# First attention of a macaron block: projections as plain fp32 products instead of three products of rounded parts

## The chip, the cores and the metric

The kernel runs on one core of a Trainium2 chip. The time is what the device takes for one launch, in microseconds. Before the change three runs took 2413.13, 2422.92 and 2428.72 us; the median, 2422.92 us, is the figure that the change is held against. The profiled execution took 2426.56 us, and the span from its first to its last instruction is 2424.6 us.

## What is computed

The reference is six layers in a row on 16 sequences of 256 tokens of width 128, all in float32, each with a layer norm ahead of it and a residual add behind:

```
x = x + 0.5 * moe0(layernorm(x))       # 8 experts, 2 chosen
x = x + attention0(layernorm(x))       # the change is in this one
x = x + 0.5 * moe0(layernorm(x))
x = x + 0.5 * moe1(layernorm(x))       # 160 experts, 8 chosen
x = x + attention1(layernorm(x))
x = x + 0.5 * moe1(layernorm(x))

attention0(h):                         # 16 heads
  q, k = h @ Wq.T, h @ Wk.T            # 16 features a head: 256 columns each
  v = h @ Wv.T                         # 64 a head: 1024 columns
  s = q.k / 4                          # for each head, causal
  a = 1 + s + s*s/2                    # a second-order Taylor exponential
  y = (a @ v) / (sum(a) + eps)
  return y @ Wo.T
```

## The kernel before, in words

All layers run in one program, whose order each engine has written out by hand: TensorE (PE), VectorE (DVE), ScalarE (ACT), GpSimd (POOL), and SyncE (SP) for transfers. Nothing is planned at build time; an engine works its list in order and waits on semaphores. The change lies in the first attention, which runs from about 209 to 718 us.

There the work goes by batch (one sequence, 256 tokens, `b` or `nb`), and within a batch by pairs of heads (`p`, 0 to 7). For a pair PE computes the scores of the next pair (`score`, L1143 and L1144), then weighs the values by this pair's scores (`weigh`, L1160). ACT squares the scores (L1263), DVE masks them (`mask`, L1362) and divides the weighed values by their sums (`divide`, L1376 and L1380). PE's `weigh` waits for the masks of its own pair and for the division two pairs back.

The tokens of a batch are prepared two batches ahead, in gaps of that order. `turn` (at p = 4) transposes the normed tokens, ACT copies them out of PSUM (`copy_turned`, L1282), `project` (at p = 6, L1185) computes q and k into PSUM's `left` and `right`. ACT and DVE then split q and k into three bf16 parts (L1288, L1369, L1293; the third by POOL, L1352), which go through DRAM (`bounce`) into rows from which the scores are made. `values` (L1193) computes v for the next batch in four pieces of 512 columns, at p = 1, 3, 4 and 5. `output` (L1201, at p = 2) multiplies the batch before by Wo, and `turn_duo` (L1168) transposes finished heads for it. At the stage's start the first two batches are prepared with nothing to hide them.

Before, `project` and `values` compute each product as three: weights and tokens are both split into a part rounded to the chip's fp32r type (`a_upper`, `hb_upper`) and what is left (`a_lower`, `hb_lower`), and upper by upper, lower by upper and upper by lower are summed in PSUM. The weights are split once, by ACT (L1302) and DVE (L1403); the tokens of each batch by ACT (L1282) and DVE (`lower_tokens`, L1386, at p = 5). The trace leaves digits out of names: `a_upper` is `a0_upper`.

Of the kernel before, what the change touches and what calls it, by code (L numbers as in the profile page):

```python
# [14 lines left out]
ALU = mybir.AluOpType  # L15
ACT = mybir.ActivationFunctionType
# [3 lines left out]
F32R = mybir.dt.float32r  # L20

P = 128
# [29 lines left out]
PAIRS0 = H0 // 2  # L52
DUOS0 = PAIRS0 // 2
V0W = E0 + 1
PROJ0 = H0 * (2 * F0 + E0)


PRODUCTS = [(i, j) for i in range(3) for j in range(3 - i)]
# [85 lines left out]
def build(nc, a, out):  # L144
    with ExitStack() as ctx:
# [70 lines left out]

        space, within = region()
        with space:
            a0_w = within("a0_w", [P, PROJ0])
            a0_wo = within("a0_wo", [P, PAIRS0, D])  # L220
        pick1 = sb("pick1", [P, HALF_TILES, EXPERTS])

# [2 lines left out]
        with space:  # L225
            half_T = within("half_T", [P, HALF_TILES * P])
            mask1 = within("mask1", [P, HALF_TILES, EXPERTS], BF16)
            junk1 = within("junk1", [P, 4, EXPERTS])
        space, within = region()
        with space:  # L230
            a0_upper, a0_lower = within("a0_upper", [P, PROJ0], F32R), within("a0_lower", [P, PROJ0], F32R)
        hnT = sb("hnT", [P, TILES * P])

        score1 = sb("score1", [P, HALF_TILES, EXPERTS])
# [9 lines left out]

        space, at = region()
        with space:
            hb_upper, hb_lower = at("hb_upper", [P, 2, SEQ], F32R), at("hb_lower", [P, 2, SEQ], F32R)
            qk_parts = at("qk_parts", [P, 2, 3, 2 * SEQ], BF16)
            qk_rest = at("qk_rest", [P, 2, 2 * SEQ])
            q_rows = at("q_rows", [ROWS, 2, H0, SEQ], BF16)  # L250
            k_rows = at("k_rows", [ROWS, 2, H0, SEQ], BF16)
            v0 = at("v0", [P, 2, 2, H0, V0W])
            score0 = at("score0", [P, RING0, SEQ + P])
            y_tok = at("y_tok", [P, 4, SEQ])
            y0_T = at("y0_T", [P, PAIRS0, SEQ])
            den0 = at("den0", [P, 2, 4])
            rec0 = at("rec0", [P, 2, 4])
# [46 lines left out]
        def stage_sems(stage, names):  # L304
            return {n: sem(f"{stage}_{n}") for n in names.split()}
# [1 line left out]
        M0 = stage_sems("moe0", "xn turned hnT hnlower logits logit sigmoid picked rooted weights wT wTcopy "  # L307
                                "stored0 stored1 stored2 stored3 load0 load1 load2 load3 gates0 gates1 gates2 gates3 "
                                "wupper wlower up gated squared hupper plower vlower down oT oturned added")
        A0 = stage_sems("attn0", "xn turned hb hblower wupper qproj kproj first rest second third bounced stacked vproj v scored squared masked weighed den rec "  # L310
                                "normed yturned yT projected added")
        A1 = stage_sems("attn1", "xn turned hb product weights qk first rest second third bounced stacked0 stacked1 vp v scored least exp tp pt "
                                "weighed yT turned2 added vset")
# [9 lines left out]

        consts = [(ident[:], a["ident"]), (moe0_router[:], a["moe0_router"]), (moe0_bias[:], a["moe0_bias"].partition_broadcast(P)),
                  (moe1_router[:], a["moe1_router"]), (moe1_bias[:], a["moe1_bias"].partition_broadcast(P)),
                  (a0_w[:, 0:H0 * F0], a["a0_wq"]), (a0_w[:, H0 * F0:2 * H0 * F0], a["a0_wk"]),
                  (a0_w[:, 2 * H0 * F0:], a["a0_wv"]),
                  (a0_wo[:], a["a0_wo"].rearrange("(c p) d -> p c d", p=P)), (causal[:], a["causal"]),
                  (a1_u[:], a["a1_u"]), (a1_v[:], a["a1_v"]), (a1_block[:], a["a1_block"]), (a1_bqk[:], a["a1_bqk"]),
                  (a1_bv[:], a["a1_bv"].partition_broadcast(P)),  # L330
# [803 lines left out]
        def attn0_tensor(pe, s, b0, b1):  # L1134
# [41 lines left out]
                last.then_inc(s["turned"], 1)  # L1176

            def project(nb):
                pe.wait_ge(s["hblower"], nb + 1)
                for k, (dst, done) in enumerate(((left, "qproj"), (right, "kproj"))):  # L1180
                    for g in range(2):
                        own = slice(k * H0 * F0 + g * P, k * H0 * F0 + (g + 1) * P)
                        products = ((a0_upper, hb_upper), (a0_upper, hb_lower), (a0_lower, hb_upper))
                        for n, (w, hb) in enumerate(products):
                            last = nc.tensor.matmul(dst[:, g * SEQ:(g + 1) * SEQ], w[:, own], hb[:, nb % 2, :],  # L1185
                                                    start=(n == 0), stop=(n == 2))
                    last.then_inc(s[done], 1)

            def values(nb, k):
                jt, c = k % 2, k // 2  # L1190
                own = slice(2 * H0 * F0 + c * 512, 2 * H0 * F0 + (c + 1) * 512)
                for n, (hb, w) in enumerate(((hb_upper, a0_upper), (hb_lower, a0_upper), (hb_upper, a0_lower))):
                    last = nc.tensor.matmul((right, left)[c][:], hb[:, nb % 2, jt * P:(jt + 1) * P], w[:, own],  # L1193
                                            start=(n == 0), stop=(n == 2))
                last.then_inc(s["vproj"], 1)

            def output(b):
                pe.wait_ge(s["yT"], b * DUOS0 + DUOS0)
# [58 lines left out]
        def attn0_scalar(act, s, b0, b1):  # L1257
# [21 lines left out]
            def copy_turned(nb):  # L1279
                act.wait_ge(s["turned"], nb + 1)  # L1280
                after(act, s["vproj"], 4 * nb - 4)
                nc.scalar.activation(hb_upper[:, nb % 2, :], right[:, 0:SEQ], ACT.Copy).then_inc(s["hb"], 1)  # L1282

            def first_parts(nb):
                after(act, s["bounced"], 32 * nb)
# [13 lines left out]
                src = (right, left)[c][:].rearrange("p (h e) -> p h e", e=E0)  # L1299
                nc.scalar.activation(v0[:, nb % 2, jt, 8 * c:8 * c + 8, 0:E0], src, ACT.Copy).then_inc(s["v"], 1)  # L1300

            nc.scalar.activation(a0_upper[:], a0_w[:], ACT.Copy).then_inc(s["wupper"], 1)  # L1302
            for nb in (b0, b0 + 1):
                copy_turned(nb)
                first_parts(nb)
# [49 lines left out]
        def attn0_vector(c, s, b0, b1):  # L1355
            dve = c.eng
            vals, left, right = bank[2:4], bank[6], bank[7]

            def mask(b, h):
                dve.wait_ge(s["squared"], b * H0 + h + 1)  # L1360
                w = score0[:, h % RING0, :]
                nc.vector.scalar_tensor_tensor(w, w, 1.0, causal[:], ALU.add, ALU.mult).then_inc(s["masked"], 1)  # L1362

            def split_rest(nb):

                after(dve, s["third"], 2 * nb)
                for c, src in enumerate((left, right)):
                    dve.wait_ge(s["first"], 2 * nb + c + 1)
                    nc.vector.tensor_tensor(qk_rest[:, c, :], src[:], qk_parts[:, c, 0, :], ALU.subtract)\  # L1369
                        .then_inc(s["rest"], 1)  # L1370

            def divide(b, p):
                n = b * PAIRS0 + p
                dve.wait_ge(s["den"], n + 1)
                after(dve, s["normed"], n - 1)
                nc.vector.reciprocal(rec0[:, p % 2, :], den0[:, p % 2, :]).then_inc(s["rec"], 1)  # L1376
                dve.wait_ge(s["rec"], n + 1)
                after(dve, s["yturned"], b * DUOS0 + p // 2 - 1)
                src = vals[p % 2][:, 0:4 * V0W].rearrange("p (q w) -> p q w", w=V0W)
                nc.vector.tensor_tensor(y_tok[:, p % 4, :].rearrange("p (q e) -> p q e", e=E0), src[:, :, 0:E0],  # L1380
                                        rec0[:, p % 2, :].unsqueeze(2).broadcast_to([P, 4, E0]), ALU.mult)\
                    .then_inc(s["normed"], 1)

            def lower_tokens(nb):
                dve.wait_ge(s["hb"], nb + 1)
                nc.vector.tensor_tensor(hb_lower[:, nb % 2, :], right[:, 0:SEQ], hb_upper[:, nb % 2, :], ALU.subtract)\  # L1386
                    .then_inc(s["hblower"], 1)

            def add(b):
                dve.wait_ge(s["projected"], b + 1)  # L1390
                xb = x[:, 2 * b:2 * b + 2, :]
                nc.vector.tensor_tensor(xb, left[:, 0:SEQ].rearrange("p (j d) -> p j d", d=D), xb, ALU.add)\
                    .then_inc(s["added"], 1)

            def stats(b):
                dve.wait_ge(s["added"], b + 1)
                tile_stats(2 * b, 2)

            c.link(nc.vector.memset(v0[:, :, :, :, E0:V0W], 1.0))
            norm_tokens(dve, s, b0)  # L1400
            norm_tokens(dve, s, b0 + 1)
            dve.wait_ge(s["wupper"], 1)
            c.link(nc.vector.tensor_tensor(a0_lower[:], a0_w[:], a0_upper[:], ALU.subtract))  # L1403
            lower_tokens(b0)
            split_rest(b0)
            lower_tokens(b0 + 1)
            split_rest(b0 + 1)
            for e in range(2):
                mask(b0, e)
            for b in range(b0, b1):  # L1410
                for p in range(PAIRS0):
                    for h in (2 * p + 2, 2 * p + 3):
                        if h < H0:
                            mask(b, h)
                        elif b + 1 < b1:
                            mask(b + 1, h - H0)
                    if p:
                        divide(b, p - 1)
                    elif b > b0:
                        divide(b - 1, PAIRS0 - 1)  # L1420
                    if p == 1 and b + 2 < b1:
                        norm_tokens(dve, s, b + 2)
                    if p == 3 and b > b0:
                        add(b - 1)
                    if p == 5 and b > b0:
                        stats(b - 1)
                    if p == 5 and b + 2 < b1:
                        lower_tokens(b + 2)
                    if p == 6 and b + 2 < b1:
                        split_rest(b + 2)  # L1430
            divide(b1 - 1, PAIRS0 - 1)
            add(b1 - 1)
            stats(b1 - 1)
# [566 lines left out]
```

## Time and profile before

| what | value |
|---|---|
| median of three runs | 2422.92 us |
| the profiled execution | 2426.56 us, span 2424.6 us |
| TensorE (PE) busy, whole span | 1615.3 us (67%), 12646 matmuls |
| VectorE, ScalarE, GpSimd busy | 1600.4, 879.9 and 1149.2 us |
| granted TensorE clock, mean over the span | 0.799 of full speed |
| chain of waits that ended last, by engine | PE 43%, DVE 23%, POOL 11%, issue 9%, DMA 5% |
| PE busy in the stage, 300 to 360 us | 54.74 of 60 us, at clock 0.86 |
| DVE and ACT busy in the same 60 us | 32.19 and 30.27 us |

A row of the timeline gives the start of an instruction (or of several merged ones, `x12`) and how long the profiler shows it, then engine, line, operation, and output from inputs. Matmuls are pipelined: one is shown for longer than it holds the engine, so what a matmul costs is read from its start to the start of the next. An fp32 product that the code writes as one call stands in the trace as two weight loads and two matmuls; an fp32r product as one of each. A bracket at a row's end is the time that the engine sat idle just before, and who ended it. The granted clock is 1.00 at 2.4 GHz and 0.50 at 1.2 GHz; a mean between them tells how the stretch was split.

### The profile page before, as it was taken

What the parts mean: (1) busy time and instruction counts of PE and PEld (TensorE: products, weight loads), DVE (VectorE), ACT (ScalarE), POOL (GpSimd) and SP (SyncE); (2) the same over time, 40 slices, a digit from 0 to 9 for tenths busy, and PEclk for the clock granted to TensorE, in tenths of its full rate; (3) what the DMA queues carried; (4) which work ended last, traced back from release to release, by engine and by line L of the source; (5) the groups of instructions that cost most, each with busy time, mean ns of one, the idle gap of its engine ahead of it and who ended that gap; (6) DMA issues with size and microseconds to landing.
All of it is one profiled execution on the core that took longest, in us unless ns stands there. A gap on an engine that the chain in (4) does not pass through costs nothing.

```text
span 2424.6 us, 42680 instructions
## 1 busy us (share of the span) xinstructions
PE 1615.3 (67%) x12646; PEld 1342.0 (55%) x12646; DVE 1600.4 (66%) x5151; ACT 879.9 (36%) x1814; POOL 1149.2 (47%) x1159
## 2 busy tenths in 40 slices
PE   4685999999988783467767766754766776677000
PEld 3564888888876562356656654542545665566000
DVE  5474555555546779657777767877986776777333
ACT  3574555555536552112212116733761221211000
POOL 1342000000003257777557637737754763764576
PEclk9896888888977887778887778876987887877555
DMA  8863777787824341489989846613446997987222
GB/s 325 229 146 55 149 129 136 137 136 130 137 47 122 92 120 63 139 265 321 293 267 290 267 161 131 123 27 94 131 124 177 319 312 247 297 267 234 88 58 55
DMA packets 363820, 414.72 MB, mean 171 GB/s; under 512 B 49668, under 2 KB 298440, under 8 KB 363592
## 3 DMA queue, kind: packets, MB, share of 16 engines
q1 hardware_dynamic: 281576, 323.85, 50.7%
q0 software_dynamic: 32768, 67.17, 9.4%
q10 hardware_dynamic: 49248, 20.99, 3.4%
q8 instruction: 103, 1.69, 0.3%
q14 instruction: 125, 1.02, 0.2%
HBM read 237.49 MB, written 174.33 MB: 170 GB/s over the span
## 4 chain that ended last, share of the span: by engine, by line
PE 43%; DVE 23%; POOL 11%; issue 9%; DMA 5%; ACT 4%; SPq 2%; DVEq 2%; ACTq 1%; POOLq 0%
PE bank L1160 8%; POOL slots_in L1094 5%; PE bank L970 5%; POOL yr L1108 5%; PE bank L958 5%; PE bank L982 4%; DVE ysum L1045 3%; DVE junk L834 3%; PE bank L1201 3%; PE bank L1193 2%; DVE score L1063 2%; DVE yg L1080 2%; DVEq L896 2%; DVE yr L1044 2%; PE bank L1168 1%
## 5 line engine op out<-in xcount | busy, mean ns | idle before, releaser
L1094 POOL DMA_INDIRECT slots_in<-xn_all,into x512 | 499.8, 976 | 296.2 <-issue 174.1
L1108 POOL DMA_INDIRECT yr<-slots_out,row x432 | 420.8, 974 | 280.6 <-issue 124.5
L958 PE MATMUL bank<-ident,xg 128*128 128x128 f32 x1152 | 197.9, 328 | 241.2 <-DVE half_T L1056 166.0
L958 PEld LDWEIGHTS bank<-ident,xg 128*128 128x128 f32 x1152 | 156.6, 167 | 263.9 <-issue 223.2
L1362 DVE SCALAR_TENSOR_TENSOR score<-score,causal 128x384 f32<-128x384 f32 x256 | 146.8, 615 | 219.0 <-ACT score L1263 219.0
L1005 ACT ACTIVATE half_T<-bank 128x512 f32<-128x512 f32 x144 | 86.0, 597 | 560.0 <-PE bank L958 388.9
L1080 DVE COPY yg<-bank 128x512 f32<-128x512 f32 x288 | 184.6, 684 | 155.6 <-PE bank L982 147.7
L1160 PE MATMUL bank<-v,score 128*128 128x65 f32 x1536 | 223.3, 302 | 39.5 <-DVE y_tok L1380 39.2
L1352 POOL TENSOR_TENSOR qk_parts<-qk_rest,qk_parts 128x512 bf16<-128x512 f32 x32 | 40.7, 1293 | 416.1 <-ACT qk_parts L1293 416.1
L1160 PEld LDWEIGHTS bank<-v,score 128*128 128x128 f32 x1536 | 211.1, 218 | 48.2 <-DVE score L1362 35.0
L970 PE MATMUL bank<-half_T,score 128*64 128x128 f32 x2304 | 207.0, 337 | 0.0
L982 PE MATMUL bank<-wd,score 64*128 64x128 f32 x2304 | 191.9, 314 | 0.0
L970 PEld LDWEIGHTS bank<-half_T,score 128*64 128x64 f32 x2304 | 165.2, 172 | 32.5 <-issue 32.2
L982 PEld LDWEIGHTS bank<-wd,score 64*128 64x128 f32 x2304 | 164.6, 217 | 30.5 <-issue 30.5
L834 DVE SCALAR_TENSOR_TENSOR junk<-place,pick 128x160 f32<-128x160 f32 x512 | 165.1, 382 | 0.0
L1063 DVE COPY score<-up_all 128x64 f32 x1152 | 143.3, 222 | 13.1 <-issue 12.9
L1044 DVE TENSOR_TENSOR yr<-yr,gate 128x1024 f32<-128x1024 f32 x54 | 66.0, 1222 | 108.4 <-DMA yr<-slots_out,row 108.4
L1263 ACT ACTIVATE score<-bank 128x384 f32<-128x384 f32 x256 | 111.3, 491 | 64.6 <-PE bank L1144 64.5
L1056 DVE COPY half_T<-bank 128x512 f32<-128x512 f32 x144 | 98.5, 684 | 52.6 <-PE bank L958 50.6
L656 DVE SCALAR_TENSOR_TENSOR xn<-bank,spread 128x512 f32<-128x512 f32 x128 | 88.2, 691 | 66.9 <-ACT h_gated L595 27.4
L1570 ACT ACTIVATE prob<-bank,least 128x256 f32<-128x256 f32 x256 | 109.1, 490 | 49.4 <-DVE least L1661 48.9
L1010 ACT ACTIVATE score<-bank 128x512 f32<-128x512 f32 x144 | 85.7, 595 | 88.6 <-PE bank L970 82.6
(205 smaller groups left out, 3491.8 us busy)
## 6 DMA issues: line engine op xcount, KB each, us to landing
xg<-slots_in SPq DMA_DIRECT2D x144, 512.0 KB
slots_out<-yg SPq DMA_DIRECT2D x144, 512.0 KB
spread<-roots SPq DMA_DIRECT2D x32, 1024.0 KB, 8.8
slots_in<-fill SPq DMA_DIRECT2D x16, 1536.0 KB, 5.5
slots_in<-fill SPq DMA_DIRECT2D x6, 3072.0 KB, 26.4
wd<-in_moe_experts ACTq DMA_DIRECT2D x576, 32.0 KB
wd<-in_moe_experts SPq DMA_DIRECT2D x576, 32.0 KB
bounce<-qk_parts SPq DMA_DIRECT2D x32, 384.0 KB, 2.8
```

The lines of the kernel that those rows point to most:

```text
L834: c.add(nc.vector.scalar_tensor_tensor(junk1[:, k % 4, :], place1[:, t, :], place8[:, half, at:at + 1], pick1[:, t, :], ALU.is_equal, ALU. ...
L958: last = nc.tensor.transpose(bank[j // QUAD][:, (j % QUAD) * P:(j % QUAD + 1) * P], xg[:, G % 4, j * D:(j + 1) * D], ident[:])
L970: last = nc.tensor.matmul(bank[2 + G % 2][e * INTER:(e + 1) * INTER, (j // 2) * P:(j // 2 + 1) * P], wu[:, G % 3, j, :], xgT[:, G % 2, j * ...
L982: last = nc.tensor.matmul(bank[4 + 2 * (G % 2) + e][:, (j // 2) * P:(j // 2 + 1) * P], hidT[rows, G % 2, (j // 2) * P:(j // 2 + 1) * P], w ...
L1044: c.link(nc.vector.tensor_tensor(rows, rows, gates, ALU.mult))
L1063: last = nc.vector.tensor_copy(wu[:, G % 3, tile, :], up_all[:, bass.ds(places[tile], INTER)])
L1080: nc.vector.tensor_copy(own[:, e], bank[4 + 2 * (G % 2) + e][:].rearrange("p (k d) -> p k d", d=D))\
L1094: nc.gpsimd.indirect_dma_start(slots_in, bass.IndirectOffsetOnAxis(into8[:, half, at:at + 1], 0), xn_all[:, own_tiles(r) + t, :], None).th ...
L1108: nc.gpsimd.indirect_dma_start(gathered_rows(u)[:, k, :], None, slots_out[half], bass.IndirectOffsetOnAxis(row8[:, half, at:at + 1], 0))\
L1160: last = nc.tensor.matmul(dst, w[:, at:at + P], v0[:, b % 2, j, h, :], start=(j == 0), stop=(j == i))
L1263: nc.scalar.activation(score0[:, h % RING0, :], scores[h % 2][:, 0:SEQ + P], ACT.Square, bias=1.0, scale=F0 ** -0.5).then_inc(s["squared"], 1)
L1362: nc.vector.scalar_tensor_tensor(w, w, 1.0, causal[:], ALU.add, ALU.mult).then_inc(s["masked"], 1)
```

## The change

The split into upper and lower parts goes away. The weights stay as loaded (three tiles `a0_wq`, `a0_wk`, `a0_wv` in place of one), the transposed tokens are copied to `hb_T` in float32, and `project` and `values` make one fp32 call for each three before. `project` waits for ACT's copy of the tokens instead of DVE's lower part. ACT's one pass over the weights, DVE's one pass over them and its pass over each batch's tokens are gone, with their semaphores. No other instruction changes, and none changes its place in an engine's order.

```diff
-            a0_w = within("a0_w", [P, PROJ0])
+            a0_wq, a0_wk = within("a0_wq", [P, H0 * F0]), within("a0_wk", [P, H0 * F0])
+            a0_wv = within("a0_wv", [P, H0 * E0])
...
-            a0_upper, a0_lower = within("a0_upper", [P, PROJ0], F32R), within("a0_lower", [P, PROJ0], F32R)
...
-            hb_upper, hb_lower = at("hb_upper", [P, 2, SEQ], F32R), at("hb_lower", [P, 2, SEQ], F32R)
+            hb_T = at("hb_T", [P, 2, SEQ])
...
             def project(nb):
-                pe.wait_ge(s["hblower"], nb + 1)
-                for k, (dst, done) in enumerate(((left, "qproj"), (right, "kproj"))):
+                pe.wait_ge(s["hb"], nb + 1)
+                for w, dst, done in ((a0_wq, left, "qproj"), (a0_wk, right, "kproj")):
                     for g in range(2):
-                        own = slice(k * H0 * F0 + g * P, k * H0 * F0 + (g + 1) * P)
-                        products = ((a0_upper, hb_upper), (a0_upper, hb_lower), (a0_lower, hb_upper))
-                        for n, (w, hb) in enumerate(products):
-                            last = nc.tensor.matmul(dst[:, g * SEQ:(g + 1) * SEQ], w[:, own], hb[:, nb % 2, :],
-                                                    start=(n == 0), stop=(n == 2))
+                        last = nc.tensor.matmul(dst[:, g * SEQ:(g + 1) * SEQ], w[:, g * P:(g + 1) * P], hb_T[:, nb % 2, :],
+                                                start=True, stop=True)
                     last.then_inc(s[done], 1)
 
             def values(nb, k):
                 jt, c = k % 2, k // 2
-                own = slice(2 * H0 * F0 + c * 512, 2 * H0 * F0 + (c + 1) * 512)
-                for n, (hb, w) in enumerate(((hb_upper, a0_upper), (hb_lower, a0_upper), (hb_upper, a0_lower))):
-                    last = nc.tensor.matmul((right, left)[c][:], hb[:, nb % 2, jt * P:(jt + 1) * P], w[:, own],
-                                            start=(n == 0), stop=(n == 2))
-                last.then_inc(s["vproj"], 1)
+                nc.tensor.matmul((right, left)[c][:], hb_T[:, nb % 2, jt * P:(jt + 1) * P], a0_wv[:, c * 512:(c + 1) * 512],
+                                 start=True, stop=True).then_inc(s["vproj"], 1)
...
-                nc.scalar.activation(hb_upper[:, nb % 2, :], right[:, 0:SEQ], ACT.Copy).then_inc(s["hb"], 1)
+                nc.scalar.activation(hb_T[:, nb % 2, :], right[:, 0:SEQ], ACT.Copy).then_inc(s["hb"], 1)
...
-            nc.scalar.activation(a0_upper[:], a0_w[:], ACT.Copy).then_inc(s["wupper"], 1)
...
-            def lower_tokens(nb):
-                dve.wait_ge(s["hb"], nb + 1)
-                nc.vector.tensor_tensor(hb_lower[:, nb % 2, :], right[:, 0:SEQ], hb_upper[:, nb % 2, :], ALU.subtract)\
-                    .then_inc(s["hblower"], 1)
...
-            dve.wait_ge(s["wupper"], 1)
-            c.link(nc.vector.tensor_tensor(a0_lower[:], a0_w[:], a0_upper[:], ALU.subtract))
-            lower_tokens(b0)
             split_rest(b0)
-            lower_tokens(b0 + 1)
             split_rest(b0 + 1)
...
-                    if p == 5 and b + 2 < b1:
-                        lower_tokens(b + 2)
```

## Rows read from the trace of the kernel before

**Rows 1.** Windows view: three of thirteen batches, their sum, and 3.7 us behind a turn.
```profile
core 0: us, PE busy (x) PEld busy (x) DVE busy (x) ACT busy (x) POOL busy (x), PEclk, DMA share, GB/s
...
294.50:325.90 31.40, 28.77 (x205) 26.45 (x204) 16.13 (x41) 15.62 (x37) 2.58 (x2) 0.84 0.80 147
325.90:355.50 29.60, 26.97 (x204) 24.61 (x204) 16.09 (x41) 15.62 (x37) 2.58 (x2) 0.88 0.74 118
355.50:383.50 28.00, 25.37 (x203) 23.12 (x203) 16.01 (x41) 15.62 (x37) 2.58 (x2) 0.94 0.77 112
...
sum 383.50, PE 349.34 PEld 319.35 DVE 209.26 ACT 202.99 POOL 33.56; mean PE 26.87 PEld 24.57 DVE 16.10 ACT 15.61 POOL 2.58
...
453.20:456.90 3.70, 3.70 (x18) 3.20 (x17) 1.50 (x6) 0.86 (x2) 0.00 (x0) 0.55 0.64 140
```

**Rows 2.** Waits view, 239 to 700 us: who waited for whom, total, times, longest.
```profile
PE bank L1160 <- DVE y_tok L1380: 37.5, 29, 2.1
...
PE bank L1143 <- DMA k_rows<-bounce: 5.5, 1, 5.5
```

**Rows 3.** Timeline, all engines, where one batch passes into the next: start, length.
```profile
448.50 1.14 ACT L1293 ACTIVATE qk_parts<-qk_rest 128x512 bf16<-128x512 f32 x2
...
448.84 1.52 PE L1160 MATMUL bank<-v,score 128*128 128x65 f32 x12 [0.53 <-DVE y_tok L1380]
...
450.05 2.14 DVE L1362 SCALAR_TENSOR_TENSOR score<-score,causal 128x384 f32<-128x384 f32 x2 [1.36 <-ACT score L1263]
...
452.89 0.63 PE L1160 MATMUL bank<-v,score 128*128 128x65 f32 x4 [2.09 <-DVE y_tok L1380]
```

**Rows 4.** Timeline of PE at full clock: one value product, then one projection.
```profile
375.45 0.48 PE L1193 MATMUL bank<-a_upper,hb_upper 128*128 128x512 f32 x1
375.77 0.39 PE L1193 MATMUL bank<-a_upper,hb_lower 128*128 128x512 f32 x1
376.00 0.40 PE L1193 MATMUL bank<-a_lower,hb_upper 128*128 128x512 f32 x1
376.24 0.28 PE L1143 MATMUL bank<-q_rows,k_rows 96*128 96x256 bf16 x1
...
444.17 0.37 PE L1185 MATMUL bank<-hb_upper,a_upper 128*128 128x256 f32 x1
...
445.68 0.28 PE L1143 MATMUL bank<-q_rows,k_rows 96*128 96x256 bf16 x1
```

**Rows 5.** Timeline of other fp32 products; then two lines' durations, min/median/max ns.
```profile
1470.74 1.03 PE L1494 MATMUL bank<-hb_T,a_w 128*128 128x256 f32 x4
1471.61 0.38 PE L1458 MATMUL bank<-k_rows,q_rows 96*128 96x256 bf16 x2
...
1444.97 2.07 PE L1494 MATMUL bank<-hb_T,a_w 128*128 128x256 f32 x4 [0.47 <-ACT hb_T L1587]
...
L1193 PE MATMUL bank<-a_upper,hb_lower x64: 387/398/632, 225.5 to 674.6; 128*128 128x512 f32 x64
...
L861 PE MATMUL bank<-half_T,shared_w x8: 1061/1061/1113, 865.2 to 867.8; 128*64 128x512 f32 x8
```

**Rows 6.** Timeline of the stage's start, all engines.
```profile
210.60 0.38 ACT L1282 ACTIVATE hb_upper<-bank 128x256 fp32r<-128x256 f32 x1 [1.62 <-PE bank L1175]
...
211.12 1.75 DVE L1403 TENSOR_TENSOR a_lower<-a_w,a_upper 128x1536 fp32r<-128x1536 f32 x1
212.91 0.42 DVE L1386 TENSOR_TENSOR hb_lower<-bank,hb_upper 128x256 fp32r<-128x256 f32 x1
...
213.39 0.58 PE L1185 MATMUL bank<-hb_upper,a_upper 128*128 128x256 f32 x1 [2.82 <-DVE hb_lower L1386]
...
239.15 0.40 PE L1143 MATMUL bank<-q_rows,k_rows 96*128 96x256 bf16 x1 [5.55 <-DMA k_rows<-bounce]
```

**Rows 7.** Groups by line and shape, 239 to 700 us: count | busy, mean ns.
```profile
L1193 PE MATMUL bank<-a_upper,hb_upper 128*128 128x512 f32 x60 | 33.5, 559 | 0.0
...
L1185 PE MATMUL bank<-hb_upper,a_upper 128*128 128x256 f32 x56 | 17.0, 304 | 0.0
```

More of the change, by code:

```diff
@@ L54 @@
 V0W = E0 + 1
-PROJ0 = H0 * (2 * F0 + E0)
 PRODUCTS = [(i, j) for i in range(3) for j in range(3 - i)]
@@ L228, in build @@
             junk1 = within("junk1", [P, 4, EXPERTS])
-        space, within = region()
-        with space:
-            a0_upper, a0_lower = within("a0_upper", [P, PROJ0], F32R), within("a0_lower", [P, PROJ0], F32R)
         hnT = sb("hnT", [P, TILES * P])
@@ L309, in build @@
                                 "wupper wlower up gated squared hupper plower vlower down oT oturned added")
-        A0 = stage_sems("attn0", "xn turned hb hblower wupper qproj kproj first rest second third bounced stacked vproj v scored squared masked weighed den rec "
+        A0 = stage_sems("attn0", "xn turned hb qproj kproj first rest second third bounced stacked vproj v scored squared masked weighed den rec "
                                 "normed yturned yT projected added")
@@ L325, in build @@
                   (moe1_router[:], a["moe1_router"]), (moe1_bias[:], a["moe1_bias"].partition_broadcast(P)),
-                  (a0_w[:, 0:H0 * F0], a["a0_wq"]), (a0_w[:, H0 * F0:2 * H0 * F0], a["a0_wk"]),
-                  (a0_w[:, 2 * H0 * F0:], a["a0_wv"]),
+                  (a0_wq[:], a["a0_wq"]), (a0_wk[:], a["a0_wk"]), (a0_wv[:], a["a0_wv"]),
                   (a0_wo[:], a["a0_wo"].rearrange("(c p) d -> p c d", p=P)), (causal[:], a["causal"]),
```

## The prediction

> **What bounds the stage now.** I began with the busy table: over the whole span no engine is above 67%, so the average decides nothing, and I went to the stage that the change touches. The windows view, cut into batches, gives thirteen of them in a steady state, 383.5 us together or 29.5 us each [rows 1]. PE shows work in 26.9 us of each, DVE in 16.1, ACT in 15.6: PE sets the pace, with some 2.6 us of waiting in each batch. Where it waits stands in the waits view and the timeline: almost all at the turn from one batch to the next, 0.53 and then 2.09 us ahead of a `weigh`, for DVE's division [rows 2, 3]. That division is late because ACT made the second parts of q and k first (448.50, 1.14 us) and the two masks behind it took 2.14 us.
>
> The batches differ in length: 28.0, 29.6 and 31.4 us, with the same DVE, ACT and POOL work [rows 1]. The granted clock tells why: 0.94, 0.88 and 0.84. Length times clock is 26.3, 26.0 and 26.4 us, so a batch is one amount of full-speed time, plus half of what it spends at 1.2 GHz. That half-speed time is twice (1 - clock) times the length: 3.4, 7.1 and 10.0 us. The fall follows the turn, where PE has waited; just behind it a stretch has 0.55 [rows 1, 3].
>
> **The change part by part.** *What a product costs on PE.* At full clock the three products of one value piece start at 375.45, 375.77 and 376.00, and the next work at 376.24: 0.79 us, of which 0.09 is a longer gap behind the first. A projection of q and k, twelve products of 256 columns, takes 444.17 to 445.68, 1.51 us [rows 4]. So one fp32r product passes in about 0.23 us for 512 columns, 0.12 for 256.
>
> An fp32 call of this shape is not in the stage, but the second attention has one with 256 columns: two calls, four matmuls, 1470.74 to 1471.61, so 0.217 us for each pass and 0.435 for a call [rows 5]. Three products of 256 columns cost 0.36. For 512 columns only durations at half clock exist: 1061 ns for an fp32 pass against 632, the longest of an fp32r product [rows 5]. The difference, 429 ns, is one more run of 512 columns at 1.2 GHz. So an fp32 pass takes each column twice as long as an fp32r product, and a call has two: four column times against three. I take 0.43 us at full clock for a 512-column pass (twice the 0.217), 0.87 for the call, and keep the first gap of 0.09: 0.96, against 0.79. If that gap hides behind the longer pass it is 0.87.
>
> *Values.* 60 pieces in the loop [rows 7], each 0.17 us longer (0.08 if the gap hides): +10.2 us (4.8). Some run at half clock, where the difference doubles; I don't charge that apart, since a batch's half-speed time is its own term above, and work put into it moves out other work.
>
> *Projections.* 14 in the loop (56 rows of four) [rows 7]. Eight passes of 0.217 are 1.74 us, with the first gap 1.82: +0.31 each (0.23), +4.3 us (3.2).
>
> *Is this time on the path?* The pieces stand between `weigh`s that follow each other without a wait, except at the turn. That wait would shrink if what ends it kept its hour, but it hangs on PE: in ACT's list the second parts stand behind the copy of a transpose that PE makes behind the projection, and squares, masks and division follow them [rows 3]. A later projection moves the whole row, wait included. So the added 1.0 us of a batch (4 x 0.17 + 0.31) is charged in full.
>
> *The token parts on DVE.* 14 subtractions of 0.42 us in the loop go [rows 6]. They cost nothing now (16.1 of 29.5 us busy), so give nothing back. `project` waits for ACT's copy instead, which is done before DVE's was: no new wait, nobody queued behind it.
>
> *The start.* Here the path changes. The tokens are copied by 210.98, but DVE is subtracting weights from 211.12 until 212.87, then tokens until 213.33, and PE starts at 213.39 [rows 6]. Without both it can start at about 211.04: 2.35 us earlier. The projection runs at half clock there: eight passes of 0.427 (four in 2.07 us with the pipe's end [rows 5]) against twelve of 0.213 is +0.85. The chain runs on over the parts, the bounce and the loads of rows to the first score at 239.15, for which PE waited 5.55 us [rows 2, 6]; the second batch's projection (+0.85) and four value pieces (two passes of 0.86 against three of 0.43 at half clock, +0.43 each) fit into that wait. Net -1.5 us. ACT's pass over the weights ran beside the norm, and gives nothing.
>
> *The sum.* 10.2 + 4.3 - 1.5 = **+13 us**, bounds +6.5 (4.8 + 3.2 - 1.5) and +17, if sixteen of the pieces, one in four, pay the half-clock price, 0.43 instead of 0.17. Against the profiled execution, 2426.56, that is 2439.6; the median of the runs is 3.6 lower, so I forecast 2436 us.
>
> *A rule weighed.* The fp32 pass of 256 columns took 217 ns at full clock [rows 5]. The Trainium skill ("TensorE: Matmul & The Clock Gate", section "Back-to-back issue gap") puts the gap between matmuls at the columns divided by 2.4 GHz, plus 2.5 ns; an estimate from that page is 109 ns for 256. By that rule the change would be a gain, worked out as rival C. The same notes ("FP8 and Floating Point Precision", "TensorE Precision Notes") give true fp32 four passes through the array, which speaks against the change, and the row agrees: two matmuls of double length.
>
> **The rivals.** *A: the clock comes back sooner.* If the dips turn short, every batch like the one of 28.0 us, thirteen batches gain 1.5 each, 19.5 us, and the sum is -6: 2417. For it: a batch's length sets where the next dip lies, and lengths change by 1.0 us. Against: nothing removes the waits that the dips follow.
>
> *B: slower by over 1%.* The same mechanism the other way, behind the same turns: all batches like that of 31.4 us, with 10 us of each at 1.2 GHz. Thirteen times 1.9 us is +25, together +38: 2461. It passes 1% (24 us) from six long batches more than now. For it: three lengths occur in one run, so the step is ready to be taken. Against: with longer value pieces more of a batch's PE time is dense streaming.
>
> *C: an fp32 pass runs one column a clock.* Then a piece is two passes of 0.23 and the gap, 0.55 instead of 0.79, and a projection eight of 0.12 and the gap, 1.04 instead of 1.51; the start gains 2.35 and 0.85. 60 x 0.24 + 14 x 0.47 + 3.2 is 24 us less: 2399. Against it stand the passes measured at both clocks [rows 5].
>
> *D: the added work hides in the waits of the turn* (2.6 us in each batch, room for 1.0). Then only the start counts: 2421. Against it stands the row of dependences above.
>
> **How the numbers follow.** One per cent, 24 us, is about what a measurement here can tell from no change; single runs of before lie 15 us apart. My forecast (dips as mixed as now, +6.5 to +17) gets 0.60, A 0.12, B 0.15, C 0.03, D 0.10. Faster by over 1%: C and a little of A, 0.04. Slower by over 1%: most of B, 0.13. Within 1%: 0.83. The range: from D's 2421 down to 2420 and up to 2455, most of the way to B. It leaves out C, half of A and half of B, and takes in the bounds of the sum (2429 to 2440).
>
> **What would show it.** In the changed trace: two matmuls for each value piece, 0.43 us from start to start at full clock, eight for a projection, 1.74 to 1.82 us to the next score; batches of clock 0.94 near 29 us; the waits of the turn as long as now; the first projection near 211.0 and the first score near 237.6. DVE some 8 us less busy. I am wrong if the passes are 0.22 (C), if the turn's waits shrink by what PE gained in work (D), or if the mean clock over the thirteen batches moves by more than 0.02 (A or B).

## The result, and the profile after

The changed kernel takes 2440.0 us (median of eight runs, 2433.02 to 2442.07), the kernel before 2418.53 (eight runs, 2411.6 to 2428.72): a ratio of 1.0083, with a 95% interval of 1.0063 to 1.0103, so 15 to 25 us more. Forecast were 2436 us and +13. The profiled execution takes 2436.31, with a span of 2434.7 us.

The windows view of the changed kernel, batch by batch from one q projection to the next, answers [rows 1] (length; busy us of each engine; then the granted clock):

```profile
261.55:290.58 29.03, 26.39 (x197) 22.72 (x196) 15.87 (x40) 15.62 (x37) 2.59 (x2) 0.94 0.80 134
290.58:320.71 30.13, 27.50 (x196) 23.45 (x196) 15.85 (x40) 15.62 (x37) 2.58 (x2) 0.89 0.83 151
...
443.00:473.67 30.67, 28.03 (x197) 23.98 (x196) 15.87 (x40) 15.63 (x37) 2.59 (x2) 0.89 0.78 131
...
504.33:535.00 30.67, 28.04 (x197) 23.98 (x196) 15.87 (x40) 15.62 (x37) 2.59 (x2) 0.89 0.75 130
535.00:567.29 32.29, 29.66 (x196) 25.60 (x196) 15.86 (x40) 15.62 (x37) 2.59 (x2) 0.84 0.71 126
...
sum 396.66, PE 362.42 PEld 310.16 DVE 206.23 ACT 203.10 POOL 33.61; mean PE 27.88 PEld 23.86 DVE 15.86 ACT 15.62 POOL 2.59
```

Thirteen batches take 396.66 us where they took 383.48, 30.5 us each instead of 29.5. ACT and POOL work as before, DVE 0.23 us less in a batch. The clock mix is nearly the old one: by the trace's record of the granted clock the batches spend 88.7 us at 1.2 GHz, 85.3 before, which is 6.8 us a batch against 6.6. Length less half of that is the full-speed time: 27.10 us, 26.22 before, **+0.88 us a batch**. The lengths have become even, though: nine of the thirteen batches are within 0.3 us of 30.5.

The timeline of PE at full clock shows the new pieces, in answer to [rows 4]:

```profile
464.91 0.61 PE L1164 MATMUL bank<-ident,y_tok 128*128 128x128 f32 x4
465.35 1.02 PE L1184 MATMUL bank<-a_wv,hb_T 128*128 128x512 f32 x2
466.21 0.27 PE L1139 MATMUL bank<-q_rows,k_rows 96*128 96x256 bf16 x1
...
467.89 1.08 PE L1184 MATMUL bank<-a_wv,hb_T 128*128 128x512 f32 x2
468.80 0.38 PE L1171 MATMUL bank<-ident,xn 128*128 128x128 f32 x2
...
473.67 1.08 PE L1178 MATMUL bank<-hb_T,a_wq 128*128 128x256 f32 x4
474.58 1.03 PE L1178 MATMUL bank<-hb_T,a_wk 128*128 128x256 f32 x4
475.45 0.27 PE L1139 MATMUL bank<-q_rows,k_rows 96*128 96x256 bf16 x1
```

A value piece is two passes in 0.86 or 0.91 us, a projection eight passes in 1.78. The longer gap behind a first weight load has moved: the transposes ahead of a piece now take 0.44 us to its start, 0.36 before.

The waits of the turn are unchanged. The waits view over 262 to 648 us, of the kernel after and of the one before (total, times, longest):

```profile
PE bank L1156 <- DVE y_tok L1369: 34.2, 26, 2.1
```

```profile
PE bank L1160 <- DVE y_tok L1380: 34.2, 26, 2.1
```

The timeline of the stage's start answers [rows 6]:

```profile
208.19 0.66 PE L1171 MATMUL bank<-ident,xn 128*128 128x128 f32 x2 [8.11 <-DVE xn L369]
...
208.94 0.38 ACT L1272 ACTIVATE hb_T<-bank 128x256 f32<-128x256 f32 x1 [3.05 <-PE bank L1171]
...
209.38 2.07 PE L1178 MATMUL bank<-hb_T,a_wq 128*128 128x256 f32 x4 [0.53 <-ACT hb_T L1272]
...
235.31 0.39 PE L1139 MATMUL bank<-q_rows,k_rows 96*128 96x256 bf16 x1 [2.83 <-DMA k_rows<-bounce]
```

The stage happens to begin 1.72 us earlier here, so times count from the first transpose (208.19, before 209.91). The first projection starts 1.19 us behind it instead of 3.48, the first score 27.1 instead of 29.2.

From the first transpose to the start of the last add the stage takes 522.6 us, 507.7 before; the rest of the program 1912.1 and 1916.9.

### The profile page after: what moved, and what is told of

Read it like the earlier page. It is cut to its first block, busy times and chain, and to the rows that moved or that the text cites. A ratio compares the mean times of both kernels' runs of the same rounds, so it can differ in the third digit from the quotient of the medians.

```text
span 2434.7 us, 42406 instructions
## 1 busy us (share of the span) xinstructions
PE 1630.2 (67%) x12518; PEld 1328.2 (55%) x12518; DVE 1596.2 (66%) x5134; ACT 878.9 (36%) x1813; POOL 1144.2 (47%) x1159
## 4 chain that ended last, share of the span: by engine, by line
PE 41%; DVE 24%; POOL 11%; issue 9%; DMA 5%; ACT 4%; SPq 2%; DVEq 2%; ACTq 1%; POOLq 0%
PE bank L1156 8%; POOL slots_in L1090 5%; PE bank L966 5%; POOL yr L1104 5%; PE bank L954 5%; PE bank L978 4%; DVE ysum L1041 3%; DVE junk L830 3%; PE bank L1184 3%; PE bank L1191 3%; DVE yg L1076 2%; DVE score L1059 2%; DVE yr L1040 2%; DVEq L892 2%; PE bank L1164 1%
## 5 line engine op out<-in xcount | busy, mean ns | idle before, releaser
L1104 POOL DMA_INDIRECT yr<-slots_out,row x432 | 415.1, 961 | 292.1 <-issue 123.3
L1059 DVE COPY score<-up_all 128x64 f32 x1152 | 139.5, 214 | 12.7 <-issue 12.3
L1253 ACT ACTIVATE score<-bank 128x384 f32<-128x384 f32 x256 | 111.3, 491 | 59.6 <-PE bank L1140 59.4
L652 DVE SCALAR_TENSOR_TENSOR xn<-bank,spread 128x512 f32<-128x512 f32 x128 | 88.1, 690 | 64.0 <-ACT h_gated L591 27.4
```

Of the source, the lines that this page charges most:

```text
L1059: last = nc.vector.tensor_copy(wu[:, G % 3, tile, :], up_all[:, bass.ds(places[tile], INTER)])
L1104: nc.gpsimd.indirect_dma_start(gathered_rows(u)[:, k, :], None, slots_out[half], bass.IndirectOffsetOnAxis(row8[:, half, at:at + 1], 0))\
L1253: nc.scalar.activation(score0[:, h % RING0, :], scores[h % 2][:, 0:SEQ + P], ACT.Square, bias=1.0, scale=F0 ** -0.5).then_inc(s["squared"], 1)
```

## The experiments

**The theory at first**: PE sets the stage's pace, so what the products add to PE's time is added to the launch, and the clock costs what it cost. **The rivals**: the clock decides (its half-speed time moves), or the waits of the turn swallow the work.

**One half of the change at a time.** In the kernel before, ACT copies the tokens to float32 first and makes the rounded ones from that copy; then either the values or the projections use the float32 ones.

```diff
-                nc.scalar.activation(hb_upper[:, nb % 2, :], right[:, 0:SEQ], ACT.Copy).then_inc(s["hb"], 1)
+                nc.scalar.activation(hb_T[:, nb % 2, :], right[:, 0:SEQ], ACT.Copy).then_inc(s["hbT"], 1)
+                act.wait_ge(s["hbT"], nb + 1)
+                nc.scalar.activation(hb_upper[:, nb % 2, :], hb_T[:, nb % 2, :], ACT.Copy).then_inc(s["hb"], 1)
...
-                for n, (hb, w) in enumerate(((hb_upper, a0_upper), (hb_lower, a0_upper), (hb_upper, a0_lower))):
...
+                nc.tensor.matmul((right, left)[c][:], hb_T[:, nb % 2, jt * P:(jt + 1) * P], a0_w[:, own],
+                                 start=True, stop=True).then_inc(s["vproj"], 1)
```

Expected of the values alone: 

> The kernel before, with only the value products as fp32 (on a float32 copy of the tokens; ACT makes the rounded tokens from that copy, 0.4 us a batch more, off the path). My theory: PE's own time is on the path in full, so each batch's full-speed time (length times granted clock) rises from 26.2 to about 26.9 us (4 x 0.17), the waits of the turn stay at 0.53 and 2.1 us, and the launch takes +10 us (about 60 x 0.17). Rival A/B, the clock decides: the full-speed time rises the same, but the half-speed time of the batches moves away from about 7 us, and the launch lands 20 us or more from +10. Rival D, the wait hides it: the turn's waits shrink by 0.7 us and the launch stays within 3 us of before.

Expected of the projections alone: 

> The kernel before, with only the projections of q and k as fp32 (the token and weight parts stay, since the values still need them, and the first projection still waits for them). My theory: full-speed time of a batch from 26.2 to 26.5 us (0.31), the first score no earlier than before but 0.85 us later, in all +5 us. Together with the values alone that makes the change, less the 2 us that the start gives back. Rival A/B: as for the values, the clock's half-speed time moves and the launch lands far from +5.

Measured: values alone 2438.83 us, ratio 1.0072 (1.0046 to 1.0098), +17 us; projections alone 2441.59, 1.0075 (1.0046 to 1.0103), +20. Each half costs nearly what the whole costs (+21.5 us). The windows view, two batches of the values alone and the sum of thirteen, then the same of the projections alone:

```profile
290.77:321.29 30.52, 27.88 (x200) 23.95 (x200) 16.09 (x41) 15.93 (x38) 2.58 (x2) 0.89 0.77 133
321.29:353.44 32.15, 29.51 (x200) 25.57 (x200) 16.10 (x41) 15.92 (x38) 2.59 (x2) 0.84 0.73 129
...
sum 399.48, PE 365.24 PEld 314.02 DVE 209.27 ACT 207.03 POOL 33.61; mean PE 28.10 PEld 24.16 DVE 16.10 ACT 15.93 POOL 2.59
```

```profile
356.07:386.32 30.25, 27.50 (x200) 24.74 (x200) 16.20 (x41) 15.92 (x38) 2.58 (x2) 0.89 0.78 129
386.32:418.24 31.92, 29.18 (x200) 26.41 (x200) 16.19 (x41) 15.91 (x38) 2.58 (x2) 0.84 0.77 143
...
sum 398.42, PE 362.80 PEld 326.73 DVE 210.51 ACT 206.93 POOL 33.58; mean PE 27.91 PEld 25.13 DVE 16.19 ACT 15.92 POOL 2.58
```

Full-speed times of a batch are 26.9 and 26.7 us, 0.7 and 0.5 over the 26.2 of before, where I had 0.7 and 0.3 (what is over with the projections is found below). But the half-speed time went to 7.6 and 7.9 us a batch, from 6.6. The kernel before has three long batches in thirteen, with some 10 us at half speed, and four short ones, with 3.4. The values alone have three long and no short one, the projections alone five and one, the changed kernel one and one. So the rival of the clock is alive, and in the change itself it moved the batches only a little.

**Less work on PE.** Upper by upper alone, one fp32r product instead of three; the two products with lower parts, and the subtractions that make those parts, are left out.

```diff
-                        products = ((a0_upper, hb_upper), (a0_upper, hb_lower), (a0_lower, hb_upper))
+                        products = ((a0_upper, hb_upper),)
...
-                for n, (hb, w) in enumerate(((hb_upper, a0_upper), (hb_lower, a0_upper), (hb_upper, a0_lower))):
+                for n, (hb, w) in enumerate(((hb_upper, a0_upper),)):
```

Expected: 

> The kernel before, with one fp32r product (upper by upper) in place of three: the lower parts and their products are left out. It asks whether PE's time counts one for one in this stage. My theory: a value piece falls from 0.79 to 0.32 us and a projection from 1.51 to 0.56, so the full-speed time of a batch falls from 26.2 to 23.4 us with the turn's waits as they are, the start gains some 4 us, and the launch takes about 42 us less. Rival D: the waits of the turn grow instead and take more than half of it: 20 us less at most.

Measured: 2434.91 us, ratio 1.0048 (1.0028 to 1.0067): 13 us *slower*, with two thirds of the products gone. My expectation missed by 55 us. The windows view says where it went:

```profile
293.87:322.12 28.25, 24.77 (x188) 22.74 (x188) 15.69 (x40) 15.08 (x38) 2.58 (x2) 0.88 0.76 121
...
474.17:504.90 30.73, 27.25 (x188) 25.23 (x188) 15.68 (x40) 15.08 (x38) 2.58 (x2) 0.78 0.76 127
...
sum 396.61, PE 353.29 PEld 327.09 DVE 202.57 ACT 196.05 POOL 33.57; mean PE 27.18 PEld 25.16 DVE 15.58 ACT 15.08 POOL 2.58
```

The batches settle at 30.73 us with a clock of 0.78. In the twelve from 293.87 on a batch spends 12.5 us at half speed, its full-speed time is 24.1 us: that fell by 2.1 us, and half of the 6.0 us of added half-speed time puts 3.0 back. Nor do PE's waits for the division stay: 41.3 us in 48 times in these twelve batches, against 34.2 us in 26 times in thirteen before.

**Holding the clock.** The next edit asks whether the clock falls because PE waits at the turn. Matmuls whose result nobody reads fill those waits; they use a PSUM bank that is free there, and the rows of the batch that begins.

```diff
+                    if b > b0 and b + 1 < b1 and p < 2:
+                        if p == 0:
+                            pe.wait_ge(s["rest"], 2 * (b + 1) + 2)
+                            pe.wait_ge(s["v"], 4 * b + 4)
+                        for n in range((4, 16)[p]):
+                            nc.tensor.matmul(left[:, 0:SEQ], k_rows[:, b % 2, 0, 0:P], q_rows[:, b % 2, 0, :], start=True, stop=True)
                     weigh(b, p)
```

Expected of it in the changed kernel: 

> The changed kernel, with matmuls whose result nobody reads put where PE waits at the turn of a batch: 4 ahead of the first weigh (about 0.5 us) and 16 ahead of the second (about 1.8 us), from batch 1 to 14. My theory: the clock falls because PE waits there, and a batch pays half of its half-speed time. With PE at work the clock stays at 1.00 through the batches, each takes its full-speed time of 27.2 us instead of 30.5, and the launch falls by 14 x 3.4, some 45 us, to 2395 us. If the fall has nothing to do with the waits, the clock stays at 0.89 and the time at 2440 us or, where the fill is too long, a few us above.

Measured: 2389.57 us, ratio to the kernel before 0.9854 (0.9823 to 0.9885), 50 us less than the 2440.0 of the changed kernel without the fill. The windows view:

```profile
262.86:290.24 27.38, 26.92 (x216) 23.33 (x216) 15.88 (x40) 15.62 (x37) 2.59 (x2) 1.00 0.77 110
...
427.13:454.50 27.37, 26.91 (x216) 23.31 (x216) 15.87 (x40) 15.63 (x37) 2.59 (x2) 1.00 0.85 148
...
sum 355.89, PE 349.98 PEld 303.15 DVE 206.33 ACT 203.11 POOL 33.66; mean PE 26.92 PEld 23.32 DVE 15.87 ACT 15.62 POOL 2.59
```

Every batch takes 27.38 us, at a clock of 1.00. So PE's standing still in the waits of the turn, 0.54 and 2.1 us, is what the falls come from. The fill takes 3.1 us off a batch: the 3.4 us that its 6.8 us at half speed cost, less 0.3 us by which the full-speed time grows (27.10 to 27.38). The Trainium skill ("TensorE: Matmul & The Clock Gate", section "HAM oscillation — how this bites in real kernels") describes a kernel whose clock falls again at each wait for a transfer between bursts of matmuls, and whose cure is to keep PE at work; the trace agrees in this, with 30.5 against 27.4 us a batch, though the waits here are shorter than the 3 to 5 us which that section gives for its kernel.

**The terms again, clock held.** The same fill in the kernel before, in each half, and with one product. Now lengths can be compared without the clock.

Expected of the kernel before: 

> The kernel before, with the same idle matmuls at the turn of a batch (4 and 16), so that the clock should stay at 1.00. It is the footing for the next three. My theory: with the clock held, every difference in PE's time counts one for one, since a batch is its full-speed time. A batch takes about 26.3 us, one less than the 27.4 of the changed kernel so held; the start is 2 us longer. Launch about 2390 - 14 x 1.0 + 2, 2378 us, faster than both kernels. Rival: the clock sets lengths in steps here too, and the held kernels lie at the same time, 2390 us.

Expected of the values alone: 

> Values alone as fp32, clock held. My theory: 60 x 0.17 us over the kernel before so held, +10 us, a batch of 27.0 us. Unheld, the values alone cost 17 us; if that was PE's own time and not the clock, it is +17 here too.

Expected of the projections alone: 

> Projections alone as fp32, clock held. My theory: 14 x 0.3 in the batches and 1.6 at the start over the kernel before so held, +6 us, a batch of 26.6 us; unheld it was 20 us, and I put the other 14 us down to the clock. If it was PE's own time, it is +20 here too.

Expected of one product: 

> One fp32r product in place of three (lower parts left out), clock held. Unheld, it took 12 us longer than the kernel before with 2 us less PE time in a batch, because it spent 12.5 us of a batch at half speed. My theory: held, a batch takes its full-speed time, 24.2 us or less, and the launch falls by 14 x 2.1 and 4 us at the start, some 33 us under the kernel before so held: about 2345 us. If the fills can't hold the clock here, the launch stays above 2370 us.

Measured: 2377.13 us (ratio to the unfilled kernel before 0.9829, 0.9811 to 0.9848), 2385.44, 2392.2 and 2365.7 us. One row and the sum of thirteen batches each, in that order:

```profile
397.43:423.90 26.47, 26.02 (x224) 23.80 (x224) 16.08 (x41) 15.61 (x37) 2.58 (x2) 1.00 0.87 150
...
sum 344.52, PE 338.68 PEld 309.57 DVE 209.30 ACT 203.00 POOL 33.60; mean PE 26.05 PEld 23.81 DVE 16.10 ACT 15.62 POOL 2.58
```

```profile
396.98:424.22 27.24, 26.79 (x221) 23.30 (x220) 16.10 (x41) 15.91 (x38) 2.59 (x2) 1.00 0.84 159
...
sum 354.03, PE 348.21 PEld 302.81 DVE 209.26 ACT 206.85 POOL 33.63; mean PE 26.79 PEld 23.29 DVE 16.10 ACT 15.91 POOL 2.59
```

```profile
401.71:428.78 27.07, 26.50 (x221) 23.84 (x220) 16.21 (x41) 15.92 (x38) 2.59 (x2) 1.00 0.82 158
...
sum 351.94, PE 344.67 PEld 309.82 DVE 210.84 ACT 206.92 POOL 33.64; mean PE 26.51 PEld 23.83 DVE 16.22 ACT 15.92 POOL 2.59
```

```profile
290.75:315.76 25.01, 23.65 (x208) 21.63 (x208) 15.69 (x40) 15.08 (x38) 2.59 (x2) 1.00 0.87 148
...
340.76:366.09 25.33, 23.57 (x208) 21.64 (x208) 15.69 (x40) 15.19 (x38) 2.59 (x2) 1.00 0.88 157
...
sum 330.58, PE 313.14 PEld 285.96 DVE 202.78 ACT 196.57 POOL 33.63; mean PE 24.09 PEld 22.00 DVE 15.60 ACT 15.12 POOL 2.59
```

Held, a batch takes 26.50 us before the change, 27.23 with the values, 27.07 with the projections, 27.38 with both (above). The whole change is +0.88 us a batch, as in the full-speed times of the unfilled pair. The launches with and without it differ by 12.4 us, or by 11 if each is held against its own runs of the unfilled kernel (31.9 and 43.1 us less). Fourteen times 0.88 is 12.3, but the agreement is in part chance. The last turn has no fill, and in these single profiles the stage's end, from the last q projection to the last add, takes 65.7 us after the change and 59.6 before, 20.5 and 6.8 us of it at half speed. First the changed kernel, then the one before, both held:

```profile
618.75:684.48 65.73, 61.84 (x442) 55.85 (x441) 30.45 (x80) 27.92 (x68) 2.59 (x2) 0.84 0.42 85
```

```profile
609.42:668.97 59.55, 54.77 (x450) 50.15 (x449) 30.29 (x80) 27.86 (x68) 2.59 (x2) 0.94 0.46 94
```

The values alone come out nearly as forecast (+8.3 us against 17 unheld), so some 9 of those 17 us were the clock. The projections alone do not: +15 us where I expected +6, of which the batches hold 7.4 (13 x 0.57). The halves sum to 1.30, more than 0.88. That is my edit: ACT's added copy of the tokens delays the squares, which start 1.23 us behind the copy of the values there and 0.76 in the kernel before so held. In the timeline of the projections alone, `weigh` starts 0.33 us behind the last score, when a division has ended at 427.27; in the kernel before so held, 0.05 us behind it:

```profile
423.96 0.60 ACT L1308 ACTIVATE v<-bank 128x512 f32<-128x512 f32 x1 [0.48 <-PE bank L1193]
...
424.87 0.42 ACT L1290 ACTIVATE hb_upper<-hb_T 128x256 fp32r<-128x256 f32 x1
425.19 0.85 ACT L1269 ACTIVATE score<-bank 128x384 f32<-128x384 f32 x2
...
426.85 0.42 DVE L1388 TENSOR_TENSOR y_tok<-bank,rec 128x256 f32<-128x256 f32 x1
...
427.09 0.22 PE L1145 MATMUL bank<-q_rows,k_rows 96*128 96x128 bf16 x1
...
427.42 1.52 PE L1161 MATMUL bank<-v,score 128*128 128x65 f32 x12
```

```profile
421.85 0.42 DVE L1386 TENSOR_TENSOR y_tok<-bank,rec 128x256 f32<-128x256 f32 x1
...
422.54 0.22 PE L1144 MATMUL bank<-q_rows,k_rows 96*128 96x128 bf16 x1
...
422.59 1.50 PE L1160 MATMUL bank<-v,score 128*128 128x65 f32 x12
```

That costs 0.28 us of the 0.57; the projection itself takes 1.78 instead of 1.51, +0.27. Of the 0.42 us between 1.30 and 0.88 some 0.14 stay open.

One product falls short again: 11 us under the kernel before so held, not 33. The first of its thirteen batches (29.5 us) still spends 12.9 us at half speed, and its end takes 66.0 us, 23.9 of them at half speed. The other twelve batches hold the clock but stand at 25.0 to 25.3 us, since another bound comes up, the transfer of the rows for the next scores. From the timeline:

```profile
391.10 0.72 PE L1186 MATMUL bank<-hb_upper,a_upper 128*128 128x256 f32 x4
...
392.62 0.28 PE L1143 MATMUL bank<-q_rows,k_rows 96*128 96x256 bf16 x1 [0.80 <-DMA k_rows<-bounce]
```

The next score comes 1.52 us behind the start of a projection's four products, after 0.80 us of waiting for `k_rows`. So in this stage PE sets the pace only down to about 25 us a batch.

**Second profiles.** The stage of the first pair differed by 14.9 us, the launches by more.

Expected of the changed kernel again: 

> The changed kernel once more, for a second profile of it. The stage took 14.9 us longer in the first pair of profiles (507.7 to 522.6), the launches some 19 us longer by their medians; the rest of the program took 1909 to 1922 us in ten profiles. My theory: the change acts in the stage alone, and the other 4 us are the spread of the rest and of the stage's half-speed time from run to run: stage 519 to 526 us, rest between 1909 and 1922. Rival: the change also costs some 5 us behind the stage, and the rest lies above 1917 here while it lies at 1912 in the kernel before.

Expected of the kernel before again: 

> The kernel before once more, for a second profile. My theory: stage 503 to 510 us, rest between 1909 and 1922 us, as for the changed kernel. Rival: the rest at 1912 us or below.

Measured: the changed kernel 2435.77 us (ten runs), ratio 1.0062 (1.0038 to 1.0085); the one run of the kernel before 2415.13. The stage takes 520.1 us in the changed kernel and 497.7 in the kernel before; the rest of the program 1922.1 and 1915.8, which taken alone speaks for the rival; but the first pair had it the other way, 1912.1 and 1916.9, and the means are 1917.1 and 1916.3. No cost outside the stage shows. The kernel before missed its range (503 to 510). The windows view of the stage's end, from the last q projection to the last add, tells why; the kernel before twice, then the changed one twice:

```profile
648.63:717.60 68.97, 62.34 (x430) 57.57 (x429) 30.36 (x80) 27.90 (x68) 2.58 (x2) 0.80 0.34 64
```

```profile
647.87:706.90 59.03, 51.56 (x430) 47.19 (x429) 30.31 (x81) 27.82 (x68) 2.58 (x2) 0.97 0.43 78
```

```profile
658.21:730.80 72.59, 67.62 (x422) 61.13 (x421) 30.54 (x81) 27.92 (x68) 2.58 (x2) 0.74 0.33 58
```

```profile
660.05:729.10 69.05, 62.96 (x422) 56.51 (x421) 30.48 (x81) 27.92 (x68) 2.59 (x2) 0.80 0.35 62
```

The same 430 matmuls take 69.0 us at a clock of 0.80 and 59.0 at 0.97. The changed kernel's 422 take 72.6 and 69.1, at 0.74 and 0.80. At half speed these ends spend 27.3 and 3.4 us before, 37.5 and 27.3 after: 15.4 and 32.4 in the means. Half of these 17.0 us is 8.5, more than the 6.8 us by which the ends differ in their means.

The mean stage is 502.7 us before and 521.3 after, +18.6 us, between the +21.5 and +16.1 of the launches' medians. By its parts, in means of two profiles each: to the first score -1.9; from there to the first of the thirteen batches -0.4; the thirteen batches +14.1 (396.85 against 382.8); the end +6.8. Of the 14.1 us the full-speed time is 11.5 (13 x 0.885); the other 2.6 are half of 5.2 us more at half speed (88.8 against 83.6).

**The clock held to the end.** The kernel before with the fill at the last turn as well, and 36 matmuls (of two constant tiles) ahead of the first score.

Expected: 

> The kernel before with the clock held at the turns, at the last turn too, and with 36 idle matmuls where PE waits for the first rows at the stage's start (about 4 us at half clock). My theory: of the stage's 461 us, 23 at the start and some 40 at the end still run at half clock or fall to it; if they run at full clock, 10 to 20 us more go, a launch near 2362 us. If single fills don't carry the clock there, the time is that of the held kernel, 2377 us.

Measured: 2382.23 us, ratio 0.9847 (0.9804 to 0.9891); its thirteen batches take 344.6 us as without the additions (344.5). Refuted: the stage takes 460.9 us, as without the additions (460.8). The end of the held kernel runs almost wholly at full clock already without a fill at the last turn (6.8 us at half speed, where I had supposed some 40), and with one it is 62.3 us instead of 59.6, 10.2 at half speed; between the first score and the thirteen batches 2.8 us are won. One product so held is faster still (2365.7 us), but it leaves out the products with lower parts. The best kernel of the study that computes all of them is therefore the one before the change with the fill at the turns of batches 1 to 14: **2377.13 us, 1.7% under the kernel before** and 2.6% under the changed one.

## Why the prediction came out as it did, point by point

- *Four column times against three*: right. At full clock a value piece costs 0.15 us more with the transposes ahead of it (0.17 forecast), a projection 0.27 (0.23 to 0.31). Rival C is out: no pass ran in half its time.
- *On the path in full, the turn's waits as they were*: right for this change. PE's waits for the division are 34.2 us in 26 times in both kernels, and held batches differ by 0.88 us (0.99 forecast). Rival D is out. As a general statement it fails: with one product the waits moved, and the rows' transfer became the bound.
- *The start*: right in its parts, 2.29 us sooner at the first projection (2.35 forecast), 2.1 at the first score in that pair, 1.9 in the means (1.5 forecast). In that pair some of it is the clock: 3.4 of the changed kernel's 27.1 us there ran at full speed, none in the other three profiles.
- *DVE's subtractions give nothing back*: in the loop no run tests it by itself; DVE is less busy by 4.2 us over the span, not by the 8 I named: those were durations, and DVE's instructions overlap in the profile.
- *The dips as mixed as now*: nearly held in the thirteen batches, 6.8 against 6.6 us a batch (6.3 in the second profile of before). That was in part luck: each half alone, with less added work, moved it to 7.6 and 7.9. The chances that I gave A and B were of the right kind, but B's mechanism is stronger than its place in the list: it made less work slower by 13 us.
- *The sum*: +13 forecast, +18.6 in the stage's profiles. The batches had 12.9 of it and took 14.1. The mis-sized term is the stage's end. I had counted there one projection and the value pieces of one batch, some 1.0 us, and no clock; in two profiles each the end took 6.8 us more, with half-speed times from 3.4 to 37.5 us, so what grew there is time at half speed and not work. How much of it the change causes stays open: two profiles of the kernel before differ by 10 us there, and 27.3 us at half speed occur in both kernels.
- *The footing*: the forecast of 2436 stands on the median of three runs, 2422.9, and that of eight is 4.4 us lower. So 2436 lies nearer to the 2440 measured than its +13 to the +21.5 of the medians, and this is luck. The profiled execution from which the rows come was 8 us above the median of eight and 11.4 us above the second profile; 10 of these are the end of its stage, 69.0 instead of 59.0 us.

## What to carry to other kernels

An fp32 call was two matmuls of twice the column time here, so three fp32r products were cheaper on PE: 1.51 against 1.78 us for a projection, 1.15 against 1.30 for a value piece with its transposes. The passes that make the parts cost 2.3 us at the start, where nothing hid them; in the loop VectorE was busy 16.1 of 29.5 us, and no cost of theirs shows. Where TensorE waits in each round of a loop, its clock is a term of its own: half-speed time went from 6.3 to 7.9 us a round over edits of less than 1 us, and to 12.5 with less work. Compare kernels with the clock held (fill the waits) before you believe that a difference of one per cent is the edit's work. And ask whether filling those waits isn't the better change: in the kernel before it gave 43 us, twice what the edit cost.

## What the runs showed of the hardware that I had not expected

- Less matmul work made the stage's batches longer than before: nine in a row of 23.9 us of full-speed time took 30.7 us each, at a clock of 0.78.
- The lengths settle: six batches in a row within 0.2 us of 30.67 in the changed kernel, nine with one product, while the kernel before goes round 28.1, 29.5 and 31.4.
- Two waits in a batch of 30 us, 0.54 and 2.1 us, were enough: in the thirteen of the changed kernel every fall of the clock came in the second of them or at most 0.6 us behind it, and with matmuls in both it stood at 1.00.
